# Last tiles' routing ahead of other work on two engines, with tables spread over the expert blocks

### What does this kernel compute?

```python
x = x + attention(layernorm(x), spatial=adj, edge=adj)      # x (1354, 256), adj (1354, 1354)
xf = layernorm(x)
probs = softmax(xf @ router_w + router_b)                   # (T, 8)
topk_p, topk_i = top_k(probs, 2)
gates = zeros((T, 8)).at[arange(T)[:, None], topk_i].set(topk_p)
h = einsum('td,edh->teh', xf, w1) + b1                      # w1 (8, 256, 512)
gated = silu(einsum('teh,ehf->tef', h, wg) + bg) * (einsum('teh,ehf->tef', h, wv) + bv)
y = einsum('tef,efd->ted', gated, w2) + b2                  # wg, wv (8, 512, 512), w2 (8, 512, 256)
x = x + einsum('ted,te->td', y, gates)
```

### What was edited?

- VectorE, after the last attention tile: the remaining `place_tile` and `choose` calls come first; `w1_rest`, all four parts of `gather_bias` of the last matrix and two split parts of that matrix follow.
- GpSimd: all scatters come first, then two of the last matrix's four low parts (chunks 2 and 3 instead of 0 and 1); one `sum_lo` goes to VectorE (`sum_rest`).
- `choose` makes the two one-hot rows in one instruction instead of two. `place_tile` has two instructions instead of four: the base of each region is now part of the running count, and the reduction writes whole numbers directly.
- The tables that only the final gathers need are worked out one piece per expert block (`late_tables`). `tables_done` is signalled before them; a new semaphore `places_known` lets the gathers begin.
- TensorE transposes the first block's rows in the middle of the very last product instead of ahead of it; the multiplications of the last matrices are cut in smaller pieces between the routing steps. Block 0 uses constants in place of loaded expert numbers.
- ScalarE takes its jobs in another order and runs one Silu on one column ahead of the blocks.

```diff
@@ -566,7 +566,7 @@
                    allow_small_or_imprecise_dtypes=True).then_inc(consts, 1)
             G.iota(region_base[:, :], pattern=[[REGION, E]], base=0, channel_multiplier=0,
                    allow_small_or_imprecise_dtypes=True).then_inc(consts, 1)
-            G.iota(thresholds[:, :, :], pattern=[[0, E], [P, TILES]], base=0, channel_multiplier=0,
+            G.iota(thresholds[:, :, :], pattern=[[REGION, E], [P, TILES]], base=0, channel_multiplier=0,
                    allow_small_or_imprecise_dtypes=True).then_inc(consts, 1)
             G.iota(block_no[:, :], pattern=[[1, 32]], base=0, channel_multiplier=0,
                    allow_small_or_imprecise_dtypes=True).then_inc(consts, 1)
@@ -651,6 +651,7 @@
                     sum_lo(4)
                 if s > 1:
                     matrix_lo(s + 3)
+                if 1 < s < TILES:
                     sum_lo(s + 3)
                 if s + 1 < TILES:
                     add_bv(s + 1)
@@ -658,15 +659,15 @@
                     count_tile(s - 4)
                     scatter(s - 4)
             count_tile(TILES - 3)
-
-            pool.wait_ge(m_hi, MATS)
-            pool.wait_ge(acc_done, KH * (MATS - 1) + 2)
-            for k in range(2):
-                chunk_lo(MATS - 1, k)
             scatter(TILES - 3)
             count_tile(TILES - 2)
             scatter(TILES - 2)
             scatter(TILES - 1)
+            pool.wait_ge(m_hi, MATS)
+            pool.wait_ge(acc_done, KH * MATS)
+            pool.wait_ge(m_lo, KH * (MATS - 1) + 2)
+            for k in range(2, KH):
+                chunk_lo(MATS - 1, k)
 
             def product_lo(e):
                 if e == 0:
@@ -710,6 +711,7 @@
                 G.tensor_tensor(x1[:n, t, :], x1[:n, t, :], picked[:n, t, 0, :], ALU.add).then_inc(part_added, 1)
 
 
+            pool.wait_ge(places_known, 1)
             for k in range(TOPK):
                 for t in range(TILES):
                     if k == 0 and t >= 3:
@@ -924,21 +926,22 @@
             for s in range(1, TILES + 1):
                 tiles(s)
             LATE = TILES + 2
+            w1_hi(LATE // 2 + 1, LATE % 2, COMB)
+            xn2T_part(TILES - 1)
             matrix_hi(MATS - 1)
-            xn2T_part(TILES - 1)
             keep_bias_row(LATE, MIX)
-            w1_hi(LATE // 2 + 1, LATE % 2, COMB)
             keep_product(2 * LATE)
-            sum_hi(MATS - 1)
+            down_hi(0)
             keep_product(2 * LATE + 1)
-            down_hi(0)
-            keep_bias_row(LATE + 1, MIX)
             slot_hi(1)
             keep_product(2 * LATE + 2)
+            keep_bias_row(LATE + 1, MIX)
+            sum_hi(MATS - 1)
             down_hi(1)
             keep_product(2 * LATE + 3)
             act.wait_ge(gate_in, 1)
             nc.scalar.activation(gate_e[:, :, :], gate_e[:, :, :], ACT.Exp).then_inc(gate_exp, 1)
+            nc.scalar.activation(warm[:, :], zeros[:, 0:1], ACT.Silu)
 
             def load_rows(b):
                 if b >= ROWS:
@@ -1263,14 +1266,15 @@
             turn_w1(LATE // 2 + 1, LATE % 2, COMB)
             rank(TILES - 3)
             route(TILES - 2)
+            multiply(LATE, 0, range(1))
             turn_xn2(TILES - 1)
-            multiply(LATE, 0, range(KH // 2))
+            multiply(LATE, 0, range(1, 2))
             route(TILES - 1)
-            multiply(LATE, 0, range(KH // 2, KH))
             rank(TILES - 2)
-            multiply(LATE, 1, range(KH - 1))
+            multiply(LATE, 0, range(2, KH))
+            multiply(LATE, 1, range(1))
             rank(TILES - 1)
-            multiply(LATE, 1, range(KH - 1, KH))
+            multiply(LATE, 1, range(1, KH))
 
             def turn_rows(b):
                 pe.wait_ge(rows_in[b % ROWS], 16 * (b // ROWS + 1))
@@ -1283,9 +1287,9 @@
                                                ident[:, :])
                 last.then_inc(bT_mm, 1)
 
+            multiply(LATE + 1, 0)
             pe.wait_ge(bias_row_done, LATE + 1)
             sum_bias(LATE + 1, MIX)
-            multiply(LATE + 1, 0)
             pe.wait_ge(prod_done, 2 * LATE)
             multiply(LATE + 1, 1)
             pe.wait_ge(prod_done, 2 * LATE + 1)
@@ -1293,9 +1297,10 @@
                 multiply(LATE + 2, 0, range(k, k + 1))
             pe.wait_ge(bias_row_done, LATE + 2)
             sum_bias(LATE + 2, MIX)
+            pe.wait_ge(prod_done, 2 * LATE + 2)
+            multiply(LATE + 2, 1, range(KH // 2))
             turn_rows(0)
-            pe.wait_ge(prod_done, 2 * LATE + 2)
-            multiply(LATE + 2, 1)
+            multiply(LATE + 2, 1, range(KH // 2, KH))
 
             def part(e, c, n):
                 return weights[:, bass.ds(e % SLOTS, 1), c:c + n].rearrange("p a n -> p (a n)")
@@ -1308,7 +1313,9 @@
                 return last
 
             def experts(s):
-                e_y, e_gu = experts_of(mybir.EngineType.PE, s)
+                if s == 1:
+                    pe.wait_ge(experts_set, 2)
+                e_y, e_gu = experts_of(mybir.EngineType.PE, s) if s > 0 else (0, 0)
                 if 0 <= s < BLOCKS:
                     pe.wait_ge(prod_lo, e_gu + 1)
                     pe.wait_ge(bT_lo, s + 1)
@@ -1347,7 +1354,6 @@
                     if b > 0:
                         pe.wait_ge(y_sum, b)
                     against(ps[:, BANK_Y, 0:D], gT[b % 2], e_y, (AT_HI2, AT_LO2), D, KH).then_inc(y_mm, 1)
-            pe.wait_ge(experts_set, 2)
             for s in range(BLOCKS + 2):
                 experts(s)
 
@@ -1519,37 +1525,28 @@
                     V.tensor_scalar(pair[:n, k:k + 1], top_idxf[:n, 0:1], top_idxf[:n, 1:2], None, op
                                     ).then_inc(routed, 1)
                 dve.wait_ge(routed, ROUTED * t + 5)
-                for k in range(TOPK):
-                    V.tensor_scalar(hot_all[:n, t, k, :], iota8[:n, :], pair[:n, k:k + 1], None,
-                                    ALU.is_equal).then_inc(routed, 1)
-                dve.wait_ge(routed, ROUTED * t + 7)
+                V.tensor_tensor(hot_all[:n, t, :, :],
+                                iota8[:n, :].rearrange("p (a e) -> p a e", a=1).broadcast_to([n, TOPK, E]),
+                                pair[:n, :].rearrange("p (k a) -> p k a", a=1).broadcast_to([n, TOPK, E]),
+                                ALU.is_equal).then_inc(routed, 1)
+                dve.wait_ge(routed, ROUTED * t + 6)
                 wait(dve, counted_done, t)
                 V.tensor_tensor(chosen[:n, t % 2, :], hot_all[:n, t, 0, :], hot_all[:n, t, 1, :], ALU.add
                                 ).then_inc(chosen_done, 1)
 
-            def place_first(t):
+            def place_tile(t):
+
                 n = width(t)
                 bank = SPARE if t >= TILES - 3 else MISC
                 dve.wait_ge(rank_mm, t + 1)
                 if t == TILES - 1:
                     dve.wait_ge(total_mm, 1)
-                V.tensor_tensor(place_in[:n, :], ps[:n, bank, 288:288 + E], region_base[:n, :], ALU.add
-                                ).then_inc(rank_sum, 1)
-
-            def place_rest(t):
-                n = width(t)
+                V.tensor_tensor(hot_place[:n, t % 2, :, :], hot_all[:n, t, :, :],
+                                ps[:n, bank, 288:288 + E].rearrange("p (a e) -> p a e", a=1)
+                                .broadcast_to([n, TOPK, E]), ALU.mult).then_inc(rank_sum, 1)
                 dve.wait_ge(rank_sum, t + 1)
-                V.tensor_tensor(hot_place[:n, :, :], hot_all[:n, t, :, :],
-                                place_in[:n, :].rearrange("p (a e) -> p a e", a=1)
-                                .broadcast_to([n, TOPK, E]), ALU.mult).then_inc(rank_hot, 1)
-                dve.wait_ge(rank_hot, t + 1)
-                V.tensor_reduce(pos_all[:n, t, :], hot_place[:n, :, :], AX_X, ALU.add).then_inc(pos_done, 1)
-                dve.wait_ge(pos_done, t + 1)
-                V.tensor_copy(posi_all[:n, t, :], pos_all[:n, t, :]).then_inc(posi_done, 1)
-
-            def place_tile(t):
-                place_first(t)
-                place_rest(t)
+                with nc.allow_low_precision("row numbers are whole"):
+                    V.tensor_reduce(posi_all[:n, t, :], hot_place[:n, t % 2, :, :], AX_X, ALU.add).then_inc(posi_done, 1)
 
             def add_mix(t):
                 n = width(t)
@@ -1602,9 +1599,7 @@
                 if s < TILES:
                     logits(s)
                 w1_rest(j // 2 + 1, j % 2, COMB)
-                if s == TILES:
-                    place_first(s - 4)
-                elif 0 <= s - 4:
+                if 0 <= s - 4:
                     place_tile(s - 4)
                 if s + 1 < TILES:
                     q_rest(s + 1)
@@ -1614,12 +1609,18 @@
                 if s == TILES - 1:
                     gather_bias(MATS - 2, range(KH // 2))
 
+            def sum_rest(j):
+                dve.wait_ge(acc_hi_done, j + 1)
+                dve.wait_ge(acc_lo_done, j)
```

(108 more changed lines are left out.)

### What did one profiled run look like?

How to read it: one execution, slowest core, us unless ns; L and a number is a source line. 1 busy time by engine, 2 the same in 40 slices (tenths; PEclk the granted TensorE clock), 3 DMA queues, 4 the chain that set the end, 5 groups by cost and what they waited for, 6 DMA issues and landing times.

```text
span 420.4 us, 8132 instructions
## 1 busy us (share of the span) xinstructions
PE 383.6 (91%) x2273; PEld 331.5 (79%) x2273; DVE 310.5 (74%) x737; ACT 178.5 (42%) x312; POOL 277.3 (66%) x303
## 2 busy tenths in 40 slices
PE   1899989999999999999999696799899999999980
PEld 1788869879889889899788475688788888888870
DVE  4686887977779889698896994577576766676754
ACT  1375584463653553554453362453233223333310
POOL 3743949977386596596597650896986740577771
PEclk9899999999999999999999998899999999999996
DMA  6871569878879789688769956547764722233245
GB/s 209 304 276 51 170 222 326 268 202 269 263 222 301 242 245 322 219 258 268 216 215 339 372 171 209 209 140 245 276 248 150 274 87 74 88 92 90 69 128 177
DMA packets 54485, 89.43 MB, mean 213 GB/s; under 512 B 4658, under 2 KB 34810, under 8 KB 53420
## 3 DMA queue, kind: packets, MB, share of 16 engines
q1 hardware_dynamic: 43044, 75.33, 53.6%
q10 hardware_dynamic: 8776, 8.03, 5.9%
q0 software_dynamic: 2624, 5.56, 4.5%
HBM read 56.13 MB, written 32.77 MB: 211 GB/s over the span
## 4 chain that ended last, share of the span: by engine, by line
PE 64%; DVE 12%; DMA 9%; issue 7%; POOL 4%; POOLq 1%; ACT 1%; DVEq 1%; ACTq 0%
PE ps L997 25%; PE ps L1306 19%; PE ps L1201 6%; DMA xblk<-expert_rows 3%; DVE acc L1418 3%; PE ps L1203 3%; PE ps L1149 2%; PE ps L1340 2%; DMA expert_out<-ysum 2%; PE ps L1282 1%; DMA picked<-expert_out,ypos_i 1%; PE ps L1051 1%; DMA expert_rows<-xn_all,posi_all 1%; POOL picked L723 1%; POOLq L720 1%
## 5 line engine op out<-in xcount | busy, mean ns | idle before, releaser
L592 POOL TENSOR_TENSOR lo<-raw,hi 128x512 fp32r<-128x512 f32 x62 | 80.9, 1333 | 53.1 <-DVE acc L1418 48.7
L1306 PE MATMUL ps<-weights,bT_hi 128*128 x232 | 73.2, 397 | 0.0
L997 PE MATMUL ps<-hi,w1T_lo 128*128 128x512 f32 x128 | 53.1, 414 | 1.1 <-DVE w1T_lo L1359 1.0
L1306 PE MATMUL ps<-weights,bT_lo 128*128 x116 | 49.2, 425 | 2.1 <-DVE bT_lo L1359 2.1
L997 PE MATMUL ps<-hi,w1T_hi 128*128 128x512 f32 x128 | 50.7, 396 | 0.0
L1306 PEld LDWEIGHTS ps<-weights,bT_hi 128*128 128x128 f32 x232 | 44.5, 192 | 7.8
L997 PE MATMUL ps<-lo,w1T_hi 128*128 128x512 f32 x128 | 50.4, 394 | 0.0
L1201 PE MATMUL ps<-v,pT_hi 128*128 128x256 f32 (+3 forms) x242 | 44.8, 286 | 0.7 <-DVE pT_lo L1359 0.7
L1754 DVE TENSOR_TENSOR ps<-ps,bias 128x512 f32<-128x512 f32 x29 | 20.3, 699 | 32.6 <-PE ps L1306 25.2
L1418 DVE SCALAR_TENSOR_TENSOR acc<-raw,b1T,acc 128x512 f32<-128x512 f32 x48 | 42.0, 874 | 1.4
L1306 PE MATMUL ps<-weights,gT_hi 128*128 x232 | 42.7, 282 | 0.0
(11 more groups left out here) (226 smaller groups left out, 969.2 us busy)
## 6 DMA issues: line engine op xcount, KB each, us to landing
expert_rows<-zeros SPq DMA_DIRECT2D x11, 1024.0 KB, 10.4
raw<-in_L_ffn_wg SPq DMA_DIRECT2D x8, 1024.0 KB, 6.5
raw<-in_L_ffn_wv SPq DMA_DIRECT2D x8, 1024.0 KB, 7.4
products<-ring SPq DMA_DIRECT2D x28, 256.0 KB, 5.6
landed<-products SPq DMA_DIRECT2D x7, 1024.0 KB, 7.6
adj_sb<-in_adj SPq DMA_DIRECT2D x10, 677.0 KB
bias<-biases SPq DMA_DIRECT2D x8, 640.0 KB, 5.2
w1raw<-in_L_ffn_w SPq DMA_DIRECT2D x8, 512.0 KB, 5.3
```

Source lines behind the costliest of these rows:

```text
L592: G.tensor_tensor(lo[j % RAWS][:, k, :], raw[j % RAWS][:, k, :], r32(hi[j % HIS][:, k, :]), ALU.subtract).then_inc(m_lo, 1)
L997: last = nc.tensor.matmul(o, a, b, start=begins and n == 0, stop=ends and n == len(m) - 1)
L1306: last = nc.tensor.matmul(o, stationary[i][:, k, :], part(e, ats[j] + k * width, width), start=n == 0, stop=n == len(m) - 1)
```

### How long did it take before?

| what | us |
|---|---|
| time, median of 3 runs | 422.89 (422.56 to 423.3) |
| span of the profiled execution | 420.4 |
| TensorE busy in the span | 383.6 (91%) |
| VectorE busy | 310.5 (74%) |
| GpSimd busy | 277.3 (66%) |
| ScalarE busy | 178.5 (42%) |
| mean granted TensorE clock | 0.979 of full speed |
| last attention product ends (L1203) | at 226.6 |
| last scatter's landing, and the load of the first rows after it, in the chain of waits | 5.32 and 2.04 |
| first matmul of the first block (L1306), start | at 260.39 |
| from 276 to 400, TensorE busy | 122.3 of 124 |

### Did it help?

Slower: a run takes 1.7% more time than it did.

| | us | runs |
|---|---|---|
| before | 423.04 (422.56 to 423.3) | 4 |
| changed | 431.19 (429.15 to 434.51) | 4 |
| ratio | 1.0168, 95% interval 1.012 to 1.0217 | |

The change makes the kernel 1.7% slower, about 7 to 8 us. The profiled execution took 429.15 us with a span of 427.4 us, against a span of 420.4 us before.

The account below looks back on a forecast made before the run. Nothing bounds the stretch before the expert blocks steadily; a chain through routing, scatters, landing and first load stops TensorE. Routing gaps 3.5, rows 2, tables 2, clock 2 to 2.5 us, near 10 together, give 413 us (409.5 to 418).

Parts of the forecast that it names:

- they fit into later blocks, where VectorE has room: Expert blocks: tables taken off the path, about 4.5 us on VectorE, fit into later blocks; leaving the path gains 2 us.
- From there TensorE is busy nearly throughout, so the end, gathers included, moves with it: From the first expert blocks to the end: the gain of near 10 us carries through to the kernel's end.
- a slower VectorE in the blocks: Strongest opposing case: this and late-product waits outweigh what routing saves, 424.5 us; chance of slower 0.03.
- The path up to the blocks: Last attention product to first expert blocks: routing, scatters, landing and first load finish earlier, rows ready near 249, not 255.9.
- The last six scatters: GpSimd ahead of the blocks: with routing first they begin near 233 and end near 242, instead of 239.4 to 249.8.
- The wait for the first rows before block 0: TensorE ahead of the blocks: it waits 3.3 us for these rows; 2 us of gain is counted from the rows.
- The head start: Gain by the first expert blocks, near 10 us: routing gaps 3.5, rows 2, tables 2, clock 2 to 2.5.
- The idle time of TensorE from 224 to 244 us: Before the blocks: shorter routing gaps and other idle time of some 5 us before 244 us; 3.5 counted from routing gaps.
- the new wait that the prediction allowed for: Last products: low parts and bias sums come late from VectorE and GpSimd, returning some gain as waits; no size given.
- The shorter routing in the attention stretch: Earlier attention tiles: shorter routing brings nothing there, as TensorE is full.

### Why was the prediction wrong?

The kernel was forecast at 413 us (409.5 to 418) and took 431.19, where the kernel before took 423.04.

- **The main cause of the measured outcome** is that the late table steps, once placed in the expert blocks, run while GpSimd prepares weights, and that such a VectorE instruction with two SBUF inputs stands still until the running GpSimd instruction ends. Five table steps were stretched from 0.17 to 1.82 us, 0.17 to 2.32, 0.34 to 1.98, 0.60 to 3.19 and 0.41 to 3.30, in sum 10.9 us, and two more by 1.3 us together; TensorE lost 15.2 us between blocks 4 and 16. With the tables back ahead of the blocks, and behind them the signal that starts GpSimd's weight work, the rest of the change took 419.35 us, a ratio of 0.9812 to the kernel before, against 1.0168 with them in the blocks. Two needless two-input additions of 0.17 us in each of twelve blocks made the kernel before 2.7% slower; as many one-input reductions of the same length left it at a ratio of 1.0011. The Trainium skill, in "SBUF — State Buffer", section "Who interferes with whom", says that a VectorE instruction with two SBUF inputs contends with a GpSimd instruction that reads SBUF, that the second to issue waits for the whole of the first, and that a reduction does not contend on trn2. The trace agrees: the 0.17 us subtraction ended with the GpSimd instruction, 0.03 us apart, and the reduction beside it took its 0.40 us.
- **The kernel before was protected by its order.** GpSimd's weight work waited for a signal that VectorE gave behind all tables, so GpSimd was idle for 12.2 us and the steps ran free. The change gives that signal first. The wait looked like slack; it also kept the two engines apart. How much of the loss the early signal brings without the tables was not tested.
- **The hold was already in the trace of the kernel before**, in the routing. Two steps of `choose` that made the one-hot rows took 3.32 us; for the last tile the same pair took 0.36:

```profile
234.45 3.32 DVE L1523 TENSOR_SCALAR hot_all<-iota,pair 128x8 f32<-128x8 f32 x2
...
241.14 0.36 DVE L1523 TENSOR_SCALAR hot_all<-iota,pair 74x8 f32<-74x8 f32 x2
```

GpSimd made two low parts from 235.09 to 237.60 us meanwhile. These steps are `tensor_scalar` instructions with one tensor and one number per partition, so they show too that the held forms are more than those with two tensors.

- **The step that failed: "they fit into later blocks, where VectorE has room".** The prediction put the cost of the moved steps inside the blocks at nothing. In a block VectorE is busy for about 3.2 of 4.87 us, but it waits for each moved step to end and then idles 1.5 us, in which it loads the next block's expert numbers into registers. So its round with such steps takes 4.70 us and the steps on top, and 0.17 us are free. One-input work of 0.72 us in each of twelve blocks, never held, turned the block into VectorE's 5.42 us and cost 1.4%; the first round after it, with no added step, took 3.61 us, since without a step to wait for most of that load runs beside earlier instructions. The late tables are 5.7 us of work without any stretching, where the prediction had about 4.5; they lie in eleven rounds, and eleven times 0.17 us of room is 1.9. So of the 15.2 us some 3.8 (5.7 less 1.9) are an estimate for the work, and the rest, 11.4, is near the 12.2 us by which the seven held steps grew.
- **"From there TensorE is busy nearly throughout, so the end, gathers included, moves with it" failed with it.** It carried over the order before, in which a block asks VectorE for nothing but its own work. At the first matmuls of six blocks TensorE idled 10.5 us, and the granted clock fell to 0.57 in a stretch of 4 us behind such gaps. The price forecast for a slower VectorE in the blocks was the whole of the other side, 424.5 us, and was too small.
- **The path up to the blocks was right in the main.** The last six scatters were forecast from 233 to 242 us and ran from 233.7 to 243.9. The wait for the first rows before block 0 is gone, and TensorE's stretch from 240 to 244 us went from 2.36 us busy to 4.00. The head start was forecast near 10 us and was 8.8 at block 4. The idle time of TensorE from 224 to 244 us, put at some 5 us, is 4.4 in the trace of the kernel before.
- **What was missing of it** is the new wait that the prediction allowed for. TensorE idled 2.4 us for the last bias sum, and its clock fell to 0.72 in that stretch. The sum came late behind a table step of 128x8 (a `tensor_scalar`, `max` with 1) that took 3.36 us instead of 0.34:

```profile
243.12 3.36 DVE L1673 TENSOR_SCALAR count<-count 128x8 f32<-128x8 f32 x1
```

It ended at 246.48, and the two low parts that the change had moved behind GpSimd's scatters ran from 243.90 to 246.45. The ends match again, though this step has one tensor as its input; it had begun 0.78 us ahead of those low parts, during the last scatter. With the tables back ahead of the blocks the same step took 2.74 us and TensorE idled 1.8 us there. This one was read from traces and not tested by itself.

- **The shorter routing in the attention stretch** brought nothing, as forecast: from 100 to 200 us TensorE is busy throughout in both traces, while VectorE's busy time there fell from 83.1 to 72.0 us. The last attention product ended 0.7 us later than before (at 228.1 and 227.4 us; the table of times before has 226.6 for the latter).

### What carries over to other kernels?

Before small VectorE steps are moved into another stage, see what GpSimd runs there. A step with two SBUF inputs was held here for the rest of a GpSimd instruction of up to 4.6 us, whatever its own size, and a small `tensor_scalar` was held through two of them in a row. Reductions and instructions with one of two inputs in PSUM ran at their own length. Give the steps such a form, or keep them where GpSimd waits, and ask of a wait that looks idle what it keeps apart. Room on an engine that works in order is the period of the engine that sets the pace less the whole round of this one. That round grows by more than the step's length if the step must be waited for, and it isn't to be had from the busy share.

### What was not expected of the hardware?

- A held VectorE instruction shows as a long busy instruction, not as idle time: the 24 two-input additions counted as 16.6 us of busy time and the 24 reductions as 3.9, and no wait of TensorE names GpSimd. The median of the additions was 168 ns and the longest 4216 ns, so the median hides it.
- Between two GpSimd instructions in a row one held VectorE instruction got through, in the one pair read for it: of two dependent additions the first was released near 278.8 us, when one GpSimd instruction ended, and the second near 281.1, when the next one did.
- Behind a step that it waited for, VectorE idled 1.5 us in every block before its next instruction, almost half as long as the rest of its round (3.2 us). In blocks without such a step the idle time was 1.07 us in most, where TensorE set the pace, and 0.33 once where VectorE did.
